# Grouping the up and down chunks of a mixture-of-experts block by fours on TensorE

## The diff under test

In each half block TensorE now issues four up chunks together and then four down chunks of the block ahead, where it took one of each in turn. The transposes of the next tokens follow the fourth up chunk, as before. The remaining routing codes (in block 4) and the register loads (in the last static block), which stood between single chunks, now stand after the four down chunks of the first half block. Nothing is computed that wasn't before, and the other engines' programs are the same.

```diff
+            def ups(i, u, e, half):
+                for c in range(4 * half, 4 * half + 4):
+                    up(i, u, e, c)
+
+            def downs(i, u, e, half):
+                for c in range(4 * half, 4 * half + 4):
+                    down(i, u, e, c)
+
             tokens_tr(0, 0)
             for i in range(NS):
                 u = i % 2
                 wait_weights(pe, QPE * i + 1)
-                for c in range(HC):
-                    up(i, u, i, c)
-                    if c == 3 and i:
+                for half in range(2):
+                    ups(i, u, i, half)
+                    if half == 0:
+                        if i == 0:
+                            pe.wait_ge(elg_ready, 1)
                         tokens_tr(i + 1, 1 - u)
                     if i:
-                        if c % 4 == 0:
-                            wait_weights(pe, QPE * i - 2 + c // 4)
-                        down(i - 1, 1 - u, i - 1, c)
-                        if i == NS - 1 and c == 1:
-                            pe.wait_ge(eb_ready, 1)
-                            pe.reg_mov(experts[0], NS - 1)
-                            pe.load(experts[1], eb[0:1, 2 * JS:2 * JS + 1])
-                        elif i == NS - 1 and c == 3:
-                            pe.wait_ge(used_ready, 1)
-                            jl = last_pair(pe)
-                        elif i == NS - 1 and c == 5:
-                            used = used_blocks(pe)
-                        if i == 4 and c == 1:
-                            pe.wait_ge(y_ready, 3)
-                            rest_of_codes()
-                    elif c == 3:
-                        pe.wait_ge(elg_ready, 1)
-                        tokens_tr(1, 1)
+                        wait_weights(pe, QPE * i - 2 + half)
+                        downs(i - 1, 1 - u, i - 1, half)
+                    if i == 4 and half == 0:
+                        pe.wait_ge(y_ready, 3)
+                        rest_of_codes()
+                    if i == NS - 1 and half == 0:
+                        pe.wait_ge(eb_ready, 1)
+                        pe.reg_mov(experts[0], NS - 1)
+                        pe.load(experts[1], eb[0:1, 2 * JS:2 * JS + 1])
+                        pe.wait_ge(used_ready, 1)
+                        jl = last_pair(pe)
+                        used = used_blocks(pe)
 
             def first_half(j):
                 ea, eb_ = [pe.snap(r, min_val=0, max_val=N_EXP - 1) for r in experts]
-                for c in range(HC):
-                    up(2 * j, 0, None, c)
-                    if c == 3:
+                for half in range(2):
+                    ups(2 * j, 0, None, half)
+                    if half == 0:
                         tokens_tr(2 * j + 1, 1)
-                    down(2 * j - 1, 1, ea, c)
+                    downs(2 * j - 1, 1, ea, half)
                 return eb_
 
             def pair(j):
                 i = 2 * j
                 eb_ = first_half(j)
                 load_experts(j + 1)
-                for c in range(HC):
-                    up(i + 1, 1, None, c)
-                    if c == 3:
+                for half in range(2):
+                    ups(i + 1, 1, None, half)
+                    if half == 0:
                         tokens_tr(i + 2, 0)
-                    down(i, 0, eb_, c)
+                    downs(i, 0, eb_, half)
...
             with pe.If(2 * jl + 1 < used):
-                for c in range(HC):
-                    up(2 * jl + 1, 1, None, c)
-                    down(2 * jl, 0, eb_, c)
+                for half in range(2):
+                    ups(2 * jl + 1, 1, None, half)
+                    downs(2 * jl, 0, eb_, half)
```

## The program it belongs to

```python
def _L0_ffn_ref(x, rw1, rw2, w1, b1, w2, b2):
    logits = _gelu(x @ rw1) @ rw2
    probs = jax.nn.softmax(logits, axis=-1)
    wgt, idx = jax.lax.top_k(probs, TOP_K)
    E = w1.shape[0]
    out = jnp.zeros_like(x)
    for e in range(E):
        Ye = _gelu(x @ w1[e] + b1[e]) @ w2[e] + b2[e]
        Ce = _gelu(b1[e]) @ w2[e] + b2[e]
        for k in range(TOP_K):
            mask = idx[..., k] == e
            active = jnp.any(mask).astype(x.dtype)
            term = jnp.where(mask[..., None], Ye, Ce)
            out = out + active * wgt[..., k:k + 1] * term
    return out
...
x = x + jnp.tanh(g_xattn[0]) * _L0_xattn_ref(_layernorm(x, axis=-1), ctx_1024, Wq, bq, Wk, bk)
x = x + jnp.tanh(g_ffn[0]) * _L0_ffn_ref(_layernorm(x, axis=-1), rw1, rw2, w1, b1, w2, b2)
```

## Baseline

| | before |
|---|---|
| median of 3 runs | 193.85 us (192.01 to 196.27) |
| the profiled execution's own time | 190.36 us |
| its span | 188.5 us |
| TensorE (PE) busy | 166.8 us, 88% |
| VectorE (DVE) busy | 126.5 us, 67% |
| ScalarE (ACT) busy | 105.8 us, 56% |
| GpSimd (POOL) busy | 107.4 us, 57% |
| granted TensorE clock, mean | 0.988 |

### Its profile

How to read it: one execution, slowest core, us unless ns; L and a number is a source line. 1 busy time by engine, 2 the same in 40 slices (tenths; PEclk the granted TensorE clock), 3 DMA queues, 4 the chain that set the end, 5 groups by cost and what they waited for, 6 DMA issues and landing times.

```text
span 188.5 us, 5291 instructions
## 1 busy us (share of the span) xinstructions
PE 166.8 (88%) x1759; PEld 139.4 (74%) x1760; DVE 126.5 (67%) x291; ACT 105.8 (56%) x266; POOL 107.4 (57%) x161
## 2 busy tenths in 40 slices
PE   6979999988779987999799697994999999879992
PEld 2456997744369986989689696994999999757661
DVE  2476689978968779799984459665566667563033
ACT  2288997899469899599683433332434434461000
POOL 3039999996789985889666155253354552222000
PEclk9999999999999999999999999999999999999968
DMA  5799545587497779758058436454555567500494
GB/s 171 259 372 380 169 123 160 173 286 270 143 320 263 250 241 379 233 178 278 18 225 308 183 118 262 190 210 167 207 196 212 210 258 268 227 7 31 175 349 167
DMA packets 20804, 40.69 MB, mean 216 GB/s; under 512 B 2517, under 2 KB 11823, under 8 KB 20786
## 3 DMA queue, kind: packets, MB, share of 16 engines
q1 hardware_dynamic: 17104, 33.49, 49.5%
q0 software_dynamic: 1936, 4.73, 8.1%
q10 hardware_dynamic: 1746, 2.24, 3.4%
HBM read 23.66 MB, written 4.60 MB: 150 GB/s over the span
## 4 chain that ended last, share of the span: by engine, by line
PE 42%; DVE 24%; DMA 13%; issue 8%; ACT 7%; ACTq 2%; POOL 1%; DVEq 1%; SPq 0%; POOLq 0%
PE bank L1319 6%; PE bank L1321 6%; PE bank L1320 6%; PE bank L1308 6%; PE bank L1310 5%; PE bank L1309 5%; DMA bqk<-in_L_xattn_bk 4%; DVE w_lo L697 4%; DVE lnT L975 3%; DMA stage<-y_table 3%; DMA probT<-x_table,gidx 2%; ACT bank L647 2%; DMA stage<-in_L_ffn_w 2%; DVE lnx L775 2%; DVE prob L861 1%
## 5 line engine op out<-in xcount | busy, mean ns | idle before, releaser
L647 ACT ACTIVATE bank<-bank,b1T 128x128 f32<-128x128 f32 x152 | 42.1, 342 | 49.7 <-PE bank L1310 46.6
L1319 PE MATMUL bank<-w_hi,cf 128*128 (+1 forms) x152 | 41.4, 273 | 9.1 <-DVE lnT L975 9.1
L1321 PE MATMUL bank<-w_hi,lnT 128*128 (+1 forms) x152 | 41.4, 273 | 0.0
L1320 PE MATMUL bank<-w_lo,cf 128*128 (+1 forms) x152 | 41.4, 272 | 0.0
L400 POOL TENSOR_TENSOR w_lo<-stage,w_hi 128x256 bf16<-128x256 f32 x52 | 39.2, 786 | 0.6
L1308 PE MATMUL bank<-cfT,stage 128*128 128x128 f16 x176 | 34.0, 219 | 0.5 <-issue 0.5
L1310 PE MATMUL bank<-cfT,stage 128*128 128x128 f16 x176 | 34.0, 219 | 0.0
L1309 PE MATMUL bank<-cfT,stage 128*128 128x128 bf16 x176 | 34.0, 219 | 0.0
L417 POOL TENSOR_TENSOR held<-cst 128x1 f32<-128x1 f32 x31 | 8.5, 276 | 35.9 <-DVE lnx L988 34.9
L975 DVE TENSOR_TENSOR lnT<-bank,cf 128x512 bf16<-128x512 f32 x38 | 26.2, 688 | 3.8 <-ACT cf L654 3.1
L512 ACT ACTIVATE w_hi<-stage 128x1024 f16<-128x1024 f32 x26 | 26.7, 1049 | 2.6 <-DMA stage<-in_L_ffn_w 2.6
(11 more groups left out here) (201 smaller groups left out, 330.9 us busy)
## 6 DMA issues: line engine op xcount, KB each, us to landing
stage<-in_L_ffn_w SPq DMA_DIRECT2D x32, 512.0 KB, 4.5
stage<-w_hi SPq DMA_DIRECT2D x12, 512.0 KB
stage<-w_lo SPq DMA_DIRECT2D x12, 512.0 KB
xs<-in_x SPq DMA_DIRECT2D x2, 512.0 KB, 7.8
stage<-y_table SPq DMA_DIRECT2D x4, 256.0 KB, 4.8
stage<-y_table ACTq DMA_DIRECT2D x4, 256.0 KB, 5.1
out<-stage SPq DMA_DIRECT2D x4, 256.0 KB, 2.0
cf<-in_ctx SPq DMA_DIRECT2D x1, 512.0 KB, 4.6
```

The costliest lines, as they stand in the source:

```text
L647: last = nc.scalar.activation(h, h, ACT.Gelu, bias=bias)
L1319: mm(o, h_hi[:, u, c, :], w2_hi[:, ex, 1, c, :], start=(c == 0), stop=False)
L1320: mm(o, h_hi[:, u, c, :], w2_lo[:, ex, 1, c, :], start=False, stop=False)
L1321: last = mm(o, h_lo[:, u, c, :], w2_hi[:, ex, 1, c, :], start=False, stop=(c == HC - 1))
```

## A guess before measuring

TensorE was taken to set the pace in the expert blocks, so only its waits could shrink: 1.5 us and twice 1.0 us in the dynamic blocks plus 0.2 us before 100 us, 3.7 us, giving 190.2 us, range 187.5 to 193.8 us.

## Timing with the edit

Change in run time: -2.4%.

| | before | after |
|---|---|---|
| median of 10 runs each | 193.68 us (190.82 to 196.27) | 187.21 us (186.69 to 188.74) |
| ratio of times | 1 | 0.9763, 95% interval 0.9711 to 0.9815 |
| profiled execution, its span | 190.36 us, 188.5 us | 189.14 us, 187.3 us |
| PE busy | 166.8 us | 167.7 us |
| DVE busy | 126.5 us | 123.5 us |

The kernel is 2.4% faster (1.9% to 2.9%), about 4.5 us. The two medians differ by more than that, because the ratio leaves out executions that are more than 1.5% above the fastest of their kernel, and the kernel before has more of these. The profiled execution of the changed kernel is its slowest: its granted clock was low between about 11 and 16 us (0.50 from 12 to 14 us), ahead of the blocks, and its first up product starts 1.65 us later than in the profile before (53.43 against 51.78 us).

A forecast was written before the change was run, and what follows sets the result against it.

The forecast's parts named there:

- TensorE issues no faster: TensorE in the expert blocks: the change removes no work; a down chunk takes 0.33 us and an up chunk 0.34 us.
- the stretch without gaps: TensorE from 132 to 160 us has no gap at all, and this stretch stays as long as it is.
- 2.0 us more: Half blocks: last up chunk 1.0 us earlier, down chunks 1.0 us later, giving GELU and split 2.0 us more.
- the first wait: Dynamic blocks, after ScalarE's 3.1 us without work before its first GELU: both shifts help, all of it gained, about 1.5 us.
- the other two: Dynamic blocks, waits of 1.1 and 2.4 us behind VectorE work: only the later deadline helps, 1.0 us each.
- 3.5 us were forecast: Gain from the three waits between 100 and 172 us together, out of 5.0 us of waiting.
- The static blocks: Before 100 us TensorE idles about 1 us in 8, but VectorE is busy splitting weights: 0.2 us gained.
- bunched register loads: Way to slower: routing codes delayed some 1.5 us, VectorE holds back weights and activations, 196 us; slower by over 2%: 0.06.
- The sum: Whole kernel: 3.5 us from the dynamic blocks' waits and 0.2 us before 100 us, 3.7 us, giving 190.2 us.
- a gain within 2%: Whole kernel: a change within 2% got chance 0.52, faster by over 2% got 0.42.

## Review

### Why the prediction was right, and what it missed

**TensorE issues no faster; right.** The prediction held that no matmul is saved and that the stretch without gaps keeps its length. The blocks of that stretch take 5.52 us both before and after.

**The main cause: up and down product stand farther apart, so that TensorE waits less for the hidden activations in the dynamic blocks.** The forecast gave GELU and split 2.0 us more, 1.0 us from earlier up chunks and 1.0 us from later down chunks. TensorE's waits for the low half of the activations fell from 9.1 to 2.9 us, and in the dynamic blocks from 5.0 to 1.2 us. With the grouping in the dynamic blocks alone the kernel took 189.63 us, ratio 0.978 (0.966 to 0.990); in the static blocks alone 192.69 us, ratio 0.998 (0.992 to 1.005), so nothing that can be measured. The gain of the change is 2.4% (0.9763, 0.9711 to 0.9815).

**Which shift helps which wait; right but for one.** TensorE waits three times for the low half of the activations in the dynamic blocks. The forecast let the first wait profit from both shifts, as it follows ScalarE, and the other two from the later deadline alone, as they follow VectorE work that starts at a complete down product. Down chunks moved 0.7 us later, with the last up chunk in its place, cut the three waits from 1.53, 1.11 and 2.38 us to 0.94, 0.45 and 1.73 us, in a kernel of 188.51 us. Up chunks complete 0.7 us earlier, with the deadline in its place, left 0.82, 1.11 and 2.06 us in one of 191.19 us; only the 0.32 us off the last was not foreseen. The whole change left 0, 0 and 1.23 us: 3.8 us less, where 3.5 us were forecast. A part of the first wait belongs to the static blocks, which the forecast didn't see: grouping these alone left 0.67 us of it.

**The static blocks: right, as a net.** The forecast gave them 0.2 us, because VectorE was full with splitting weights. Waits for the activations fell from 4.1 to 1.7 us there, and nearly all of it came back: 0.93 us of waiting for up weights that GpSimd had still to split, and 1.17 us without work behind the register loads.

**Missed: the new idle times of TensorE, 3.6 us in all.** The prediction named bunched register loads only as a way to a slower kernel, through VectorE, and gave them no price in its sum. They cost TensorE's own time: 1.17 us in the last static block, and 1.04 and 1.43 us ahead of the second blocks of two of the five pairs. TensorE's sequencer must read the next experts from a table there. Its last wait for activations used to stand 2.3 us ahead of the end of the block, three up and four down chunks, and the two loads, 0.3 us each, were done while the queued matmuls ran. Now that wait stands only four down chunks, 1.3 us, ahead of the end, and in these two pairs the loads run together with the fetch of the next weights, at up to 418 GB/s, and take 0.54 to 0.91 us each. They begin only 0.5 us ahead of the end of the block (131.3 against 131.78 us). In the other three pairs of the changed kernel, at the same place in the order, they took 0.30 to 0.31 us and left no idle time; in the last two of these they begin 1.2 us ahead of the end of the block. An estimate from these durations: at 0.30 us each, the two long pairs of loads would have been done 0.5 and 0.9 us sooner, so that half or more of the 1.04 and 1.43 us comes from their length and the rest from their late start. With the loads placed ahead of the waits all three idle times are gone and the kernel takes 183.69 us, ratio 0.965 (0.950 to 0.980). That is 187.21 - 183.69 = 3.5 us under the changed kernel by the medians, and (0.9763 - 0.9648) x 191 = 2.2 us by the two ratios to the kernel before. This kernel both places the loads earlier and has them run outside the fetch (0.30 to 0.31 us each), so it doesn't part the two. That the fetch makes the loads slower is read from their coinciding and wasn't tried by itself.
**Missed: the clock.** The sum counted waits by their length alone. In the second profile of the kernel before, 2.00 us without work ahead of the first residual matmul were followed by a granted clock of 0.5 (1.2 GHz in place of 2.4), and with the static blocks grouped alone a wait of 2.40 us was followed by the same, which cost 1.7 us in one block. Waits of 2.38 and 2.42 us, one in each profile of the kernel before, had no such drop behind them. So a wait of this length costs nothing more in one execution and 1.7 us in another. The changed kernel has no idle time over 1.5 us in its blocks, and its eleven executions beside the profiled one had a mean granted clock of 0.987 to 0.998; thirteen executions of the kernel before had 0.962 to 0.991. That fits with its narrow spread (186.69 to 188.74 us against 190.82 to 196.27 us) and with a gain above the 2.85 us by which the two profiles differ. But the mean clock doesn't account for the spread: four executions of the kernel before with the same mean clock, 0.987, took 189.95, 190.07, 190.29 and 194.65 us. What spreads them, and whether shorter waits prevent the drops, was not isolated and stays open. The page "TensorE: Matmul & The Clock Gate" of the Trainium skill (What's actually happening) gives the clock two levels, 1.2 and 2.4 GHz, which these rows agree with.

**The sum: near, and in part by luck.** 190.2 us were forecast, a gain of 3.7 us from 193.85 us, with a range of 187.5 to 193.8 us. The ratio makes the gain 4.5 us, and 0.9763 x 193.68 = 189.1 us lies in the range; the median itself, 187.21 us, is 0.3 us under its lower end. By the two profiles there are 6.2 us less of waiting for activations, 3.6 + 0.9 = 4.5 us of new idle time, and 1.0 us that vanished ahead of the first residual matmul, which has varied from 0 to 2.0 us between kernels and is not explained here: 6.2 - 4.5 + 1.0 = 2.7 us, beside the 2.85 us found. In the dynamic blocks the net is only 3.8 - 2.5 = 1.3 us, where 3.5 us were forecast, since 2.5 us of register loads were missing from the sum. What lifts the gain from 2.85 to 4.5 us is not shown; the profile before, of 190.36 us, is of a faster execution than all ten that were timed (190.82 us and more), and that after is of the slowest. The forecast was near because the idle time that it left out is about offset by these gains that it didn't foresee either. It held a gain within 2% for somewhat likelier than a larger one (0.52 against 0.42); measured were 2.4%.

### What to carry to other kernels

Where two products alternate chunk by chunk and an activation stands between them, list for each wait whether it follows the producer or something whose place is fixed; only a later deadline helps the second kind (here 0.65 us off each of two waits for 0.7 us, against 0 and 0.32 us from producing earlier). A wait moved towards the end of a block takes away the queued work that hid the sequencer's register loads behind it, so place such loads ahead of the wait: here that was worth another 2 to 3.5 us, beside the 4.5 us of the change. A smaller shift can do as well if it keeps some queued work: the deadline moved by two chunks in place of three, with the last up chunk left where it was, took 188.51 us, ratio 0.977 (0.965 to 0.989).

### What the runs showed of the hardware

- A register load of TensorE's sequencer from the expert table in SBUF took 0.30 to 0.31 us while 0 to 246 GB/s were moved, and 0.54 to 0.91 us while 258 to 418 GB/s were moved. The longest register loads of ScalarE and VectorE in the changed kernel were 1.3 and 1.2 us.
- The granted clock fell to half behind 2.00 and 2.40 us without matmuls, and did not behind 2.38 and 2.42 us in two executions of the kernel before.
- The issue interval of the chunks doesn't depend on their order: alternating between two products or four chunks of one at a time, a block takes 5.52 us.
